# Decoder layer: weight splits moved to GpSimd, four key buffers instead of two, and new instruction orders on all engines up to the first expert step

### Which function is being tuned?

```python
def attn(x, w_qkv, w_out, b_out, proj):              # 8 heads, blocks of 32 tokens
    q, k, v = split(x @ w_qkv.T)                     # to (batch, head, block, 32, 16)
    qp = elu(einsum('bhcsd,hdf->bhcsf', q, proj)) + 1
    kp = elu(einsum('bhcsd,hdf->bhcsf', k, proj)) + 1
    kv = einsum('bhcsf,bhcsd->bhcfd', kp, v)
    z = 1 / (einsum('bhcsf,bhcf->bhcs', qp, kp.sum(3)) + 1e-8)
    return merge(einsum('bhcsf,bhcfd->bhcsd', qp, kv) * z) @ w_out.T + b_out

def xattn(q, k, v, ...):                             # 16 heads of 8, 128 context tokens of width 64
    attn = softmax((q @ Wq + bq) @ (k @ Wk + bk).T / sqrt(8))
    return merge(attn @ (v @ Wv + bv)) @ Wo + bo

def ffn(x, ...):                                     # 32 experts of width 64, the best 8 per token
    aff = sigmoid(x @ Wr + br); top_v, top_i = top_k(aff, 8)
    w_full = scatter(top_v / (top_v.sum() + 1e-9))
    shared = (silu(x @ Wg_s + bg_s) * (x @ Wu_s + bu_s)) @ Wd_s + bd_s
    down = (silu(x @ Wg + bg) * (x @ Wu + bu)) @ Wd + bd          # every expert, every token
    return shared + einsum('te,teh->th', w_full, down)

x = x + attn(layernorm(x), ...)                      # x: 32 x 128 x 128, all float32
x = x + xattn(layernorm(x), ctx, ctx, ...)           # ctx: 32 x 128 x 64
x = x + ffn(layernorm(x), ...)
```

### Which lines change?

The high parts of the gate weights (`gate_split_hi`, ScalarE) and of the cross-attention weights (`cross_weights_hi`, ScalarE, one piece) and the four operations of `routing_weights` (VectorE) go to GpSimd, the cross-attention weights now in three pieces with a wait for each on TensorE. `KS` has four buffers instead of two, two of them laid over `HC` and `ctxT`, and `keys` no longer waits for `keys_block`. `features(0)` now comes behind the transposes of lane 1, with three products of zeros around them, and the lists of all four engines are reordered up to the first expert step; from there on they stay, but for loops that are written out. On GpSimd, `gate_split_lo` of the last chunk comes later, and `up_split_lo` of the last chunk last. Left out below: the removed functions, and the lists behind the middle of the first stage.

```diff
@@ -170,7 +170,7 @@
-KS = [sb(f"KS{i}", [P, CORE_W], F32R) for i in range(2)]
+KS = [sb(f"KS{i}", [P, CORE_W], F32R)[:, :] for i in range(2)] + [HC[:, :], ctxT[:, :].bitcast(F32R)]
@@ -324,6 +324,7 @@
+CROSS = [slice(STACK, 2 * STACK), slice(2 * STACK, 2 * STACK + D), slice(0, STACK)]
@@ -434,10 +435,33 @@
         pool.tensor_scalar(bqm[:, :], of(xat, XAT, "bq"), of(xat, XAT, "lo_q"), None,
                            ALU.mult).then_inc(x_bias, 1)
-    def cross_weights_lo():
-        pool.wait_ge(wx_hi, 1)
-        pool.tensor_tensor(WXL[:, :], xat[:, 0:2 * STACK + D], WXH[:, :].bitcast(F32),
-                           ALU.subtract).then_inc(wx_lo, 1)
+    def cross_weights(i):
+        w = CROSS[i]
+        pool.wait_ge(ld_xat, 16)
+        pool.tensor_copy(WXH[:, w], xat[:, w]).then_inc(wx_hi, 1)
+        pool.wait_ge(wx_hi, i + 1)
+        pool.tensor_tensor(WXL[:, w], xat[:, w], WXH[:, w].bitcast(F32), ALU.subtract).then_inc(wx_lo, 1)
+    def gate_split_hi(c):
+        a, b = CHUNKS[c]
+        pool.wait_ge(ld_raw[0], 16)
+        pool.tensor_copy(GATE[0][:, a:b, :], raw_gate[:, a:b, :]).then_inc(gate_hi, 1)
+    def routing_weights():
+        pool.wait_ge(ld_rt, 16)
+        pool.tensor_copy(WR[0][:, :], of(rt, RT, "wr")).then_inc(rt_hi, 1)
+        pool.tensor_copy(BD[:, :], of(rt, RT, "bd")).then_inc(rt_hi, 1)
+        pool.wait_ge(rt_hi, 2)
+        pool.tensor_tensor(WR[1][:, :], of(rt, RT, "wr"), WR[0][:, :].bitcast(F32),
+                           ALU.subtract).then_inc(rt_lo, 1)
+        low = slice(2 * E, 4 * E)
+        pool.wait_ge(rt_lo, 1)
+        pool.tensor_tensor(BD[low, :], of(rt, RT, "bd")[low, :], BD[low, :].bitcast(F32),
+                           ALU.subtract).then_inc(rt_lo, 1)
+        pool.wait_ge(rt_lo, 2)
     def gate_split_lo(c):
@@ -459,31 +483,46 @@
     warm_zeros()
     constants()
-    value_columns()
     norm_scale(0, 0)
     norm_scale(1, 0)
+    cross_weights(0)
+    low_biases()
+    cross_weights(1)
+    cross_weights(2)
+    value_columns()
+    routing_weights()
+    up_split_hi(0)
     residual_bias(0, 0)
+    up_split_lo(0)
+    gate_split_hi(0)
+    norm_scale(0, 1)
+    residual_bias(0, 1)
+    gate_split_lo(0)
+    gate_split_hi(1)
+    gate_split_lo(1)
+    gate_split_hi(2)
+    gate_split_lo(2)
+    gate_split_hi(3)
     residual_bias(1, 0)
-    low_biases()
-    cross_weights_lo()
-    for c in range(0, 5):
-        gate_split_lo(c)
-    for c in range(0, 3):
-        up_split_hi(c)
-    up_split_lo(0)
+    up_split_hi(1)
     up_split_lo(1)
-    for c in range(3, 6):
-        up_split_hi(c)
-    norm_scale(0, 1)
-    for c in range(2, 5):
-        up_split_lo(c)
-    residual_bias(0, 1)
-    up_split_lo(5)
+    norm_scale(1, 1)
+    up_split_hi(2)
+    up_split_lo(2)
+    gate_split_lo(3)
+    gate_split_hi(4)
+    gate_split_lo(4)
+    up_split_hi(3)
+    residual_bias(1, 1)
+    gate_split_hi(5)
+    up_split_lo(3)
+    up_split_hi(4)
+    up_split_lo(4)
+    up_split_hi(5)
     gate_split_lo(5)
-    residual_bias(1, 1)
-    norm_scale(1, 1)
     norm_scale(0, 2)
     norm_scale(1, 2)
+    up_split_lo(5)
     route_safe()
     selected()
     route_weights()
@@ -551,7 +590,7 @@
-        act.activation(KB[gi][:, :, j, :], KS[gi % 2][:, :].bitcast(F32).rearrange("p (b k) -> p b k", k=P),
+        act.activation(KB[gi][:, :, j, :], KS[gi].bitcast(F32).rearrange("p (b k) -> p b k", k=P),
@@ -647,118 +676,132 @@
     proj_blocks()
     fold_hi(0, 1, 0)
     fold_hi(1, 0, 0)
+    fold_hi(2, 1, 1)
     norm_hi(0, 0)
-    fold_hi(2, 1, 1)
+    value_weights_hi()
+    norm_hi(1, 0)
+    fold_hi(3, 0, 1)
     features(0)
-    norm_hi(1, 0)
-    value_weights_hi()
-    cross_weights_hi()
     features(1)
     features(2)
     context_hi()
+    features(3)
+    features(4)
+    keys_hi(0)
     values(0)
     values(1)
-    fold_hi(3, 0, 1)
-    features(3)
-    for c in range(0, 4):
-        gate_split_hi(c)
-    features(4)
+    scores_out(0, 0)
     features(5)
-    keys_hi(0)
+    keys_block(0, 0)
     features(6)
-    scores_out(0, 0)
-    gate_split_hi(4)
-    keys_block(0, 0)
     features(7)
+    keys_hi(1)
+    features(8)
+    scores_out(0, 1)
     keys_block(0, 1)
     keys_block(0, 2)
-    keys_hi(1)
+    keys_hi(2)
     keys_block(0, 3)
-    features(8)
     features(9)
+    normed_out(0, 0)
+    features(10)
+    keys_hi(3)
+    features(11)
     keys_block(1, 0)
-    scores_out(0, 1)
-    keys_hi(2)
+    features(12)
+    features(13)
     keys_block(1, 1)
-    features(10)
     keys_block(1, 2)
+    norm_hi(0, 1)
+    values_x()
+    scores_out(1, 0)
+    features(14)
+    queries_hi(0)
+    features(15)
+    queries_hi(1)
     keys_block(1, 3)
-    normed_out(0, 0)
     keys_block(2, 0)
...
@@ -844,9 +887,7 @@
-        if gi >= 2:
-            dve.wait_ge(kb_done, 4 * (gi - 1))
-        dve.scalar_tensor_tensor(out=KS[gi % 2][:, :], in0=proj_bank[:, :],
+        dve.scalar_tensor_tensor(out=KS[gi], in0=proj_bank[:, :],
@@ -985,104 +1026,92 @@
...
     weights_centred(1, 1)
+    weights_centred(2, 0)
     moments(0, 0)
-    weights_centred(2, 0)
+    moments(1, 0)
     weights_centred(3, 2)
     norm(0, 0)
-    moments(1, 0)
     fold_lo(0, 1, 0)
     fold_lo(1, 0, 0)
+    norm(1, 0)
     norm_lo(0, 0)
-    norm(1, 0)
     fold_lo(2, 1, 1)
+    value_weights_lo()
+    norm_lo(1, 0)
     features(0)
-    norm_lo(1, 0)
-    value_weights_lo()
     features(1)
-    features(2)
     fold_lo(3, 0, 1)
     context_parts()
+    features(2)
     features(3)
     features(4)
     keys(0)
     features(5)
-    routing_weights()
     features(6)
     features(7)
     keys(1)
     features(8)
+    normalise(0)
+    keys(2)
     features(9)
-    keys(2)
-    normalise(0)
     features(10)
     residual(0, 0)
     moments(0, 1)
+    keys(3)
+    output_bias()
+    norm(0, 1)
     features(11)
-    keys(3)
-    norm(0, 1)
     features(12)
-    output_bias()
+    norm_lo(0, 1)
     features(13)
-    norm_lo(0, 1)
     features(14)
+    queries(0)
     features(15)
-    queries(0)
+    queries(1)
     maxima(0)
-    queries(1)
-    normalise(1)
     maxima(1)
     split_maxima(0)
+    normalise(1)
     split_maxima(1)
-    residual(1, 0)
     add_maxima(0)
-    moments(1, 1)
     add_maxima(1)
     queries(2)
+    residual(1, 0)
...
@@ -1147,6 +1194,10 @@
+    def fill_first(count):
+        fill(feat_bank[0], count)
@@ -1276,6 +1327,7 @@
+        pe.wait_ge(wx_lo, 2)
@@ -1293,6 +1345,7 @@
+            pe.wait_ge(wx_lo, 3)
@@ -1450,109 +1503,113 @@
     warm_up()
     fold_weights(0, 1, 0)
     fold_weights(1, 0, 0)
+    fold_weights(2, 1, 1)
     norm_transposed(0, 0)
-    fold_weights(2, 1, 1)
+    fold_weights(3, 0, 1)
+    fill_first(2)
+    norm_transposed(1, 0)
+    value_weights_transposed()
+    fill_first(1)
     features(0)
-    fold_weights(3, 0, 1)
-    norm_transposed(1, 0)
     features(1)
-    value_weights_transposed()
     features(2)
+    values(1)
+    scores(0)
+    features(3)
+    scores(1)
+    features(4)
+    keys(0)
     values(0)
-    values(1)
-    features(3)
-    for n in range(0, 3):
-        scores(n)
-    features(4)
+    scores(2)
+    scores(3)
     features(5)
-    keys(0)
     features(6)
-    scores(3)
+    scores(4)
     features(7)
-    scores(4)
+    keys(1)
+    features(8)
     outputs(0, 0)
-    keys(1)
-    fill_lane(3)
-    features(8)
-    features(9)
     scores(5)
-    features(10)
     scores(6)
     scores(7)
+    fill_lane(3)
     keys(2)
     outputs(0, 1)
+    features(9)
+    features(10)
+    feature_major(0, 0)
+    features(11)
+    project(0, 0)
+    keys(3)
+    features(12)
     scores(8)
-    scores(9)
-    features(11)
-    feature_major(0, 0)
-    features(12)
-    project(0, 0)
-    scores(10)
     features(13)
-    keys(3)
-    features(14)
     fill_lane(2)
     bias_projected()
+    scores(9)
+    values_x()
+    norm_transposed(0, 1)
+    scores(10)
+    scores(11)
+    features(14)
+    queries(0)
+    features(15)
+    scores(12)
     fill_lane(3)
-    norm_transposed(0, 1)
-    scores(11)
-    values_x()
-    features(15)
-    queries(0)
...
```

More of the change, by code:

```diff
@@ L615, in sum_out @@
                                bias=of(rt, RT, "down_b")).then_inc(f_y[l], 1)
[L617 to L621, removed]
             def selector(half):
@@ L634, in value_weights_hi @@
                 act.activation(WVH[:, :], proj_bank[:, 0:D], ACT.Copy).then_inc(wv_hi, 1)
-            def cross_weights_hi():
-                act.wait_ge(ld_xat, 16)
-                act.activation(WXH[:, :], xat[:, 0:2 * STACK + D], ACT.Copy).then_inc(wx_hi, 1)
             def context_hi():
@@ L695, in _ @@
             keys_block(3, 0)
-            features(14)
-            norm_hi(0, 1)
-            values_x()
-            scores_out(1, 0)
-            features(15)
-            queries_hi(0)
+            normed_out(1, 0)
             keys_block(3, 1)
             keys_block(3, 2)
[L704 to L709, removed]
             exp_scores(0, 0)
```

(238 more changed lines are left out.)

7 lines of the change are left out of this document (2 added, 5 removed).

### Where does the old version spend its time?

One profiled execution on the slowest core, in us unless ns is written; L12 is line 12 of the kernel. 1 busy time (PEld: TensorE's weight loads), 2 busy tenths in 40 slices (PEclk: granted clock), 3 DMA queues, 4 the chain that ended last, 5 costly groups with the idle time before them and its releaser, 6 DMA issues.

```text
span 123.4 us, 3346 instructions; the slowest of 8 cores (123.1 to 123.6 us)
## 1 busy us (share of the span) xinstructions
PE 113.2 (92%) x1305; PEld 92.7 (75%) x1305; DVE 88.8 (72%) x241; ACT 71.4 (58%) x144; POOL 32.1 (26%) x60
## 2 busy tenths in 40 slices
PE   6998969979899997989998979999999899999991
PEld 2244959767856854868795969999899799999991
DVE  0768376995678489887889686879678657676751
ACT  4443899987997950748497685434253443434340
POOL 8453279990088023200002000011116100000000
DMA  3989940000000027000000000000000000000001
GB/s 84 175 323 329 310 128 0 5 0 8 3 0 5 5 45 319 0 5 0 0 5 0 0 8 0 0 0 0 5 0 0 0 3 24 24 0 0 0 0 43
DMA packets 2559, 5.72 MB, mean 46 GB/s; under 512 B 240, under 2 KB 1904, under 8 KB 2160
## 3 DMA queue, kind: packets, MB, share of 16 engines
q1 hardware_dynamic: 2256, 5.25, 13.9%
q10 hardware_dynamic: 288, 0.26, 0.9%
HBM read 5.25 MB, written 0.26 MB: 45 GB/s over the span
## 4 chain that ended last, share of the span: by engine, by line
PE 66%; DVE 15%; ACT 9%; issue 6%; POOL 0%; DVEq 0%; ACTq 0%; POOLq 0%
PE bank L1413 10%; PE bank L1131 10%; PE bank L1133 8%; PE bank L1132 8%; PE bank L1149 6%; PE bank L1137 4%; PE bank L1396 3%; PE bank L1331 3%; PE bank L1174 3%; PE bank L1349 2%; PE bank L1311 2%; DVE negm L863 2%; ACT HMK L548 2%; DVE phi L815 2%; ACT KB L554 1%
## 5 line engine op out<-in xcount | busy, mean ns | idle before, releaser
L609 ACT ACTIVATE phi<-bank,rt 128x256 f32<-128x256 f32 x34 | 16.2, 476 | 23.6 <-PE bank L1133 23.6
L1413 PE MATMUL bank<-expf,raw_gate 128*128 128x256 f32 x60 | 17.8, 377 | 0.0
L950 DVE SCALAR_TENSOR_TENSOR upm<-bank,rt,phi 128x256 f32<-128x256 f32 x22 | 10.5, 478 | 6.6 <-ACT phi L609 6.5
L1131 PE MATMUL bank<-XTH,GATE 128*128 128x256 f32 x34 | 14.5, 428 | 0.0
L1131 PE MATMUL bank<-XTH,CH 128*128 128x256 f32 x32 | 10.4, 324 | 2.4 <-DVE CL L806 1.2
L1149 PE MATMUL bank<-zeros 128*128 128x512 bf16 x30 | 10.4, 481 | 0.9 <-POOL zeros L411 0.9
L578 ACT ACTIVATE PT<-bank 128x512 f32<-128x512 f32 x16 | 8.7, 601 | 4.0 <-PE bank L1331 3.9
L863 DVE TENSOR_REDUCE negm<-bank 128x4 f32<-128x512 f32 x16 | 10.3, 683 | 1.0 <-PE bank L1311 0.9
L362 POOL TENSOR_SCALAR veps<-mv 128x2 f32<-128x2 f32 x4 | 0.9, 226 | 38.5 <-DVE mv L776 38.5
L554 ACT ACTIVATE KB<-KS,xat 128x512 fp32r<-128x512 f32 x16 | 10.8, 722 | 0.0
L815 DVE SCALAR_TENSOR_TENSOR phi<-expf,bank 128x512 f32<-128x512 f32 x11 | 7.4, 684 | 4.6 <-ACT expf L519 2.6
(11 more groups left out here) (175 smaller groups left out, 301.8 us busy)
## 6 DMA issues: line engine op xcount, KB each, us to landing
raw_gate<-gate_in SPq DMA_DIRECT2D x1, 1088.0 KB, 8.9
raw_up<-up_in SPq DMA_DIRECT2D x1, 1088.0 KB, 12.0
raw_gate<-down_in SPq DMA_DIRECT2D x1, 1088.0 KB, 4.9
xat<-xat_in SPq DMA_DIRECT2D x1, 775.5 KB, 5.3
X<-x_in SPq DMA_DIRECT2D x2, 128.0 KB, 3.7
ctxT<-ctx_in SPq DMA_DIRECT2D x1, 256.0 KB, 5.6
wqkv<-wqkv_in ACTq DMA_DIRECT2D x1, 192.0 KB, 3.0
att<-att_in SPq DMA_DIRECT2D x1, 128.0 KB, 4.6
```

Source lines behind the costliest of these rows:

```text
L609: act.activation(silu[n % 3], gu_bank[n % 2][:, 0:LW], ACT.Silu, bias=of(rt, RT, "gate_b")[:, u:u + 1]).then_inc(f_s, 1)
L950: dve.scalar_tensor_tensor(out=dst, in0=gu_bank[n % 2][:, LW:2 * LW], scalar=of(rt, RT, "up_b")[:, u:u + 1], in1=silu[n % 3], op0=ALU.add, ...
L1131: pe.matmul(dst, wh, mh, start=start, stop=False)
L1413: pe.matmul(dst, raw_down[:, u, :], hid[n % 4], start=first, stop=last).then_inc(f_d, 1)
```

### How long did it take before?

| what | value |
|---|---|
| time, median of 3 (lowest, highest) | 125.68 us (125.51, 129.41) |
| profiled execution | 125.82 us, its span 123.6 us |
| spans of the eight cores | 123.1 to 123.6 us |
| granted TensorE clock, all cores | 1.00 |
| busy: PE / VectorE / ScalarE / GpSimd | 113.2 / 88.8 / 71.4 / 32.1 us |
| GpSimd busy in 0 to 40 us / 40 to 60 us | 24.3 / 2.5 us |

### What was predicted before the run?

The prediction took the first stage's loop through TensorE, ScalarE and VectorE as the place to gain: 4.2 us won, less 0.4 and 1.0 us, makes 2.8 us, so 122.9 us, between 120.8 and 125.6 us.

### Faster or slower?

Change in run time: -1.1%.

The changed kernel takes 124.15 us (median of 7 runs, 123.81 us at the lowest) against 125.52 us before: a ratio of 0.989, with a 95% interval of 0.986 to 0.992. That is 1.4 us, half of what was forecast (2.6 us, to 122.9 us). It lies inside the stated range and within 2%, an outcome that the prediction gave 0.38, against 0.50 for more than 2%.

What follows compares the result with a forecast made beforehand.

Steps and rivals of the forecast that it cites:

- That the gain must be won in the first two stages: In the last 49 us TensorE has hardly any gap; any gain must come earlier, above all in the first stage.
- The routing weights off VectorE: First stage: four routing operations stand on VectorE from 22.66 us to the phi at 25.2 us; moving them gains 2.5 us.
- ScalarE's copies: First-stage loop: ScalarE loses 1.16 us of WXH and 2.2 us of gate copies; about 0.5 us is on the chain.
- The early fold: First stage: TensorE waits 1.19 us for the last CL ahead of its fifth feature step; folding earlier removes that wait.
- The freer key buffers are worth nothing by themselves: Key buffers: the freer buffers mostly let the lists be shuffled and by themselves gain nothing.
- VectorE slowed beside GpSimd: GpSimd, busy into the second stage, slows VectorE's casts and normalisations, some on the chain: 1.0 us lost.
- The down weights: Their load lands later, near 65 us, still ahead of its use at 77 us.
- The start: features(0) comes about 1 us later, behind lane 1's transposes, some already counted in the 1.2 us: 0.4 us lost.

### Why was the prediction right in direction and half right in size?

The main cause of the measured outcome, 124.15 us instead of 125.52 us, is that the copies taken off ScalarE shorten the first stage, and that the new orders of the steps (the new lists), which take cores at full clock a further 0.6 us forward, come with a fall of TensorE's clock around 50 us on some cores. The moves to GpSimd alone, with the steps in their order of before (the old lists), took 123.69 us with the clock at 1.000 on all 32 cores of four runs; the whole change takes 124.15 us, with 12 of 40 cores at 0.986. With only ScalarE's copies moved, in the old lists too, the time fell from 125.51 to 124.23 us. In five compared runs the slowest core at full clock ended at 120.7 to 122.0 us and the slowest of all at 121.8 to 123.4 us; the difference, run by run 0.5 to 1.4 us and 1.1 us on average, is what the fallen clock costs. Without it the change would stand near 123.1 us, an estimate from these runs that no run shows.

That the forecast fell inside its range is luck in part. Its sum said 2.8 us, and the median core at full clock did gain 2.6 us, but from other terms: 2.5 us for the routing weights were 0.25 to 0.5 us, 0.5 us for ScalarE's copies were 1.3 to 1.7 us, 1.2 us for the fold were 0.5 us, and the fall of the clock, some 1.1 us, was not in the sum.

**That the gain must be won in the first two stages: right.** The last output follows the logits by 50.4 us before and after; nothing changed behind the first expert step.

**The routing weights off VectorE, 2.5 us: this step failed.** They did stand on the chain of waits, from 22.66 to 25.2 us. But VectorE was not what set the pace there. With the routing weights left on VectorE and only ScalarE's copies moved, cores at full clock end at 121.5 us; with both moved, at 121.25 us. By the time of the slowest core it is 124.23 against 123.69 us. In the new lists, putting them back costs 0.25 us on the median core as well. The term is worth a tenth of its size on the median core, a fifth in the time. TensorE itself had stood still for only 0.61 us behind the phi that follows these operations, at 25.95 us in the kernel before. The waits of VectorE between 9 and 42 us on core 0 say why (total, times, longest). The kernel before:

```profile
DVE phi L815 <- ACT expf L519: 2.6, 3, 1.2
DVE KS L849 <- ACT HMK L548: 2.0, 3, 0.8
```

The old lists with ScalarE's copies moved and the routing weights left on VectorE:

```profile
DVE KS L845 <- ACT HMK L559: 2.2, 3, 0.8
...
DVE phi L811 <- ACT expf L530: 1.1, 3, 0.6
```

The old lists with the routing weights moved too:

```profile
DVE KS L860 <- ACT HMK L574: 3.4, 4, 1.2
...
DVE phi L826 <- ACT expf L545: 0.8, 3, 0.3
```

VectorE waited 4.6 us for ScalarE before, in those two rows alone. Without ScalarE's copies it is 3.3 us. Taking the routing weights, by then 1.29 us long, off VectorE raises it again to 4.2 us: two thirds of what was taken away came back as a wait for ScalarE.

**ScalarE's copies, taken as 0.5 us for 3.4 us of work: mis-sized.** The chain of waits counted 0.46 us of the one copy of the cross-attention weights and nothing of the gate copies. Moved alone, these copies brought cores at full clock from 123.2 to 121.5 us, 1.7 us, and the time from 125.5 to 124.2 us. The chain of waits follows one path, and the copies stood just beside it: the four gate copies (1.81 us) came directly ahead of ScalarE's part of features(4), for which VectorE then waited. That each such wait hands on the delay is the reading that fits; the runs show the sum of the copies, not each one.

**The early fold, 1.2 us: half.** Alone in the old lists it took the time from 125.49 to 124.98 us, 0.5 us. With the moves in the old lists that wait had shrunk to 0.4 us by itself, as the fold's copy on ScalarE no longer stood behind that of the cross-attention weights (on core 0 it begins at 15.54 us instead of 16.44 us), so the two terms overlap and could not be added.

**"The freer key buffers are worth nothing by themselves": open, and a bad guide.** With two buffers, and ScalarE's key blocks brought forward so that the lists can run at all, the new lists took 4.0% longer than the kernel before, every core below full clock. The new lists depend on the buffers, so the two are one item.

**VectorE slowed beside GpSimd, 1.0 us lost: the mechanism was right, the size stays open.** Lane 1's normalisation took 1.58 us instead of 0.61 us and a cast 0.98 us instead of 0.17 us, on every core. When GpSimd was kept from splitting there, both were fast again and TensorE waited 0.5 us instead of 1.5 us, yet the routing logits came only 0.3 us sooner after the first maximum of the cross-attention. The splits held back then slowed the low part of the next maximum (0.62 us, for which TensorE waited 0.60 us) and a later cast (0.66 us), so 0.3 us is the gain of moving this collision, not the price of all of them. The Trainium skill, page "SBUF — State Buffer", says that the pair of ports that VectorE and GpSimd share is an exclusive lock: whichever of a GpSimd operation and a VectorE operation that needs the pair (one in a two-port performance mode, or one with two inputs in SBUF if the GpSimd operation reads SBUF) starts first holds it for the whole instruction, and the other fully blocks (section "SBUF: two separate sides"). The trace agrees at this place: the two normalisations, 0.3 us each when alone, stand beside a cast of 0.51 us and a split of 0.99 us on GpSimd, and the 8-column cast behind them ends only with the next split.

**The down weights, forecast to land near 65 us: earlier, and harmless as forecast.** Their load is issued at 54.70 us on core 2 and such a load took 5.5 us on core 0, so they are there by about 60 us; TensorE's waits name it nowhere.

**What the prediction did not have at all: the clock.** Core 4 of the changed kernel, the slowest, in stretches (the first number behind the stretch is its length, then busy PE, PEld, DVE, ACT, POOL; the number behind POOL's is the granted clock):

```profile
44.00:48.00 4.00, 3.94 (x30) 3.35 (x28) 3.37 (x11) 3.54 (x7) 1.01 (x3) 1.00 0.00 0
48.00:50.00 2.00, 0.54 (x5) 0.24 (x4) 2.00 (x4) 1.17 (x3) 1.92 (x3) 1.00 0.00 0
50.00:52.00 2.00, 2.00 (x36) 1.61 (x36) 1.62 (x4) 0.38 (x1) 1.92 (x4) 0.62 0.04 8
52.00:54.00 2.00, 1.68 (x7) 0.96 (x6) 0.99 (x3) 0.56 (x1) 2.00 (x4) 0.53 0.00 0
54.00:56.00 2.00, 1.43 (x11) 1.29 (x11) 1.94 (x3) 1.37 (x3) 1.92 (x4) 1.00 0.00 0
```

The same stretches of core 0 with the moves alone in the old lists:

```profile
44.00:48.00 4.00, 3.31 (x22) 2.30 (x21) 3.57 (x15) 0.66 (x2) 1.67 (x3) 1.00 0.79 276
48.00:50.00 2.00, 2.00 (x16) 1.78 (x15) 1.82 (x5) 1.76 (x5) 0.00 (x0) 1.00 0.00 0
50.00:52.00 2.00, 1.28 (x12) 1.00 (x13) 1.67 (x6) 0.80 (x2) 0.00 (x0) 1.00 0.04 8
```

In the first, TensorE is busy 0.54 of 2 us ahead of the fall, and then the clock is at 0.62 and 0.53, that is mostly at the lower of its two levels (1.2 of 2.4 GHz), for some 3.5 us. From its first maximum of the cross-attention to the routing logits such a core takes 30.4 us, its neighbours at full clock 29.2 us: 1.2 us. The Trainium skill, page "TensorE: Matmul & The Clock Gate", section "What's actually happening", says that a monitor sets the clock "based on how busy the PE has been recently". That agrees with where the clock falls; that one idle gap decides it is not shown. Core 2 has the same gap and keeps its clock; shortening the gap to 0.5 us (GpSimd held back) left two of 16 cores at 0.972, and six of 16 below full clock in two further executions (127.09 and 136.36 us); filling it with six products of zeros left none of 16 cores below full clock, against 12 of 40, but in two further executions (128.46 and 137.57 us) seven of 16 were. What the runs do show is that the new lists bring it: with them and all copies back 19 of 24 cores lose clock, with them and two key buffers 16 of 16, while three kernels with the old lists (the moves alone, ScalarE's copies alone, the early fold) lose it on none of 96, and the kernel before on none of 176. TensorE is busy for 6.4 us between 45 and 54 us on core 0 of the changed kernel, for 7.6 us in the kernel before and with the moves alone, and for 7.7 us with the products of zeros. That this sparser stretch as a whole is what does it fits most of the counts, and stays a reading. Nor was it taken apart whether the orders make it sparse or GpSimd's splits do, which run in it in all kernels with the new lists and end by 42.0 us on core 0 with the moves alone.

**The start, taken as 0.4 us lost: too small on most cores.** On core 0 the first phi stands at 11.92 us instead of 11.50 us, as forecast, but the median of the eight cores is 12.4 us instead of 11.5 us. Not foreseen: on two cores GpSimd begins the cross-attention weights just as VectorE normalises lane 1, which then takes 1.75 or 1.86 us instead of 0.6 us. With GpSimd held back there, it takes 0.6 us on all cores and the spread of the full-clock spans falls from 2.2 to 1.3 us, but the time stays at 124.16 us, since the cores that lose clock set it in three of four runs.

### What carries over to other kernels?

Price a removal by whom the engine waits for. Here operations on the chain that belonged to an engine which itself waited for another at the neighbouring steps (VectorE, 4.6 us of waits for ScalarE) were worth a tenth to a fifth of their length, and copies on the engine that was waited for some three times their share of the chain. When a kernel must keep TensorE's clock, look after every reordering at the spans and clocks of all cores: here lists that were 0.6 us faster on a core at full clock lost 1.1 us on the slowest of the eight. Try the moves in the old order before rewriting the order; here that smaller change was the better one, 123.69 against 124.15 us, and no core lost clock.

### What did the runs show of the hardware?

VectorE is held up by GpSimd instruction by instruction: a pair of normalisations that takes 0.60 us alone took 1.58 us beside GpSimd's splits, on all eight cores, and up to 1.86 us elsewhere, while operations of VectorE that read a bank of TensorE keep their length (two maxima 1.28 us beside a split, 1.29 us without one). A small operation is not spared: a cast of 8 columns took 0.98 us instead of 0.17 us. Nor is the price fixed: the four routing operations took 2.5 us beside GpSimd's copies and splits in the kernel before, and 1.29 us beside them with ScalarE's copies moved.

The fall of the clock differs from core to core and from run to run with the same program: 28 of 40 cores kept the full clock and 12 lost it, all 12 with the same mean, 0.986.
